# Graph network on one core: the places of 16 steps in one load, a ring of 24 one-hot rows, packed limits for DVE

### Which function is being tuned?

```python
def _rgcn_layer(x, src, dst, edge_type, w_rel, root, bias):
    N = x.shape[0]
    seg = dst * NUM_REL + edge_type
    xs = x[src]
    sums = jax.ops.segment_sum(xs, seg, num_segments=N * NUM_REL)
    cnt = jax.ops.segment_sum(jnp.ones(seg.shape, x.dtype), seg, num_segments=N * NUM_REL)
    mean = (sums / jnp.maximum(cnt, 1.0)[:, None]).reshape(N, NUM_REL, -1)
    return jnp.einsum('nrd,rdo->no', mean, w_rel) + x @ root + bias

edge_type = jnp.argmax(msg[:, 16:-16], axis=1)
h = jnp.maximum(_layernorm(x), 0.0)
h = jax.nn.relu(_rgcn_layer(h, src, dst, edge_type, w_rel1, root1, b1))
x = x + _rgcn_layer(h, src, dst, edge_type, w_rel2, root2, b2)
```

### Which lines change?

PE loads the places of 16 steps at once, ahead of the first of them, where it loaded those of the next quad after a quad's second matmul. The one-hot ring has 24 rows; its tensor has 28, and the last 16 of them are also `dT`, so DVE waits at the fourth quad until the last products of the first stage are made. DVE's two limits for a unit are packed into 16 bits, and one load brings those of two units. The number of matmuls, one-hot rows, gathers and bytes stays.

```diff
+LOAD = 16
+LOADS = -(-STEPS // LOAD)
...
-O_RING = 12
+O_RING = 24
+O_OWN = 12
...
-        dT = sb("dT", [P, 2, GROUP])
+        one_hot = sb("one_hot", [P, O_OWN + 2 * K, P])
+        dT = one_hot[:, O_OWN:, :].rearrange("p (a k) n -> p a (k n)", a=2)
         outr = sb("outr", [P, 3, K, C])
-        one_hot = sb("one_hot", [P, O_RING, P])
...
-            def one_hots(layer, q):
+            def one_hots(layer, q, word):
                 if q % 3 == 0:
                     u = q // 3 if layer == 0 else UNITS - 1 - q // 3
-                    need, clear = ((need_up, clear_up), (need_down, clear_down))[layer]
-                    groups = dve.value_load(need[0:1, u:u + 1], min_val=1, max_val=AG)
-                    fours = dve.value_load(clear[0:1, u:u + 1], min_val=1, max_val=BANKS)
-                    dve.wait_ge(S["ready"][layer], groups)
+                    if word is None or u % 2 == layer:
+                        word = dve.value_load(hold[0:1, layer, u // 2:u // 2 + 1], min_val=0, max_val=(1 << 31) - 1)
+                    held = word >> (16 * (u % 2))
+                    dve.wait_ge(S["ready"][layer], held & 255)
                     alone(dve, S["dve_ticks"])
-                    dve.wait_ge(S["clear"][layer], fours)
+                    dve.wait_ge(S["clear"][layer], (held >> 8) & 255)
                     alone(dve, S["dve_ticks"])
-                wait(dve, S["added"][layer], q - 2)
+                if q == O_OWN // 4:
+                    for h in range(2):
+                        dve.wait_ge(S[("M", "M2")[layer]][h], len((ITEMS1, ITEMS2)[layer]))
+                wait(dve, S["added"][layer], q - O_RING // 4 + 1)
...
-            def places_of(layer, q):
-                sq = q if layer == 0 else QUADS - 1 - q
+            def places_of(u):
                 _, at = nc.values_load_multi_w_load_instructions(
-                    step_at[0:1, 4 * sq:4 * sq + 4, :].rearrange("p s v -> p (s v)"), engines=[mybir.EngineType.PE],
-                    min_val=0, max_val=(4 * RING - 1) * C, skip_runtime_bounds_check_because="places modulo 32")
+                    step_at[0:1, LOAD * u:LOAD * u + LOAD, :].rearrange("p s v -> p (s v)"),
+                    engines=[mybir.EngineType.PE], min_val=0, max_val=(4 * RING - 1) * C,
+                    skip_runtime_bounds_check_because="places modulo 32")
                 return at
             def adds(layer):
-                after = places_of(layer, 0)
+                u = None
                 for q in range(QUADS):
-                    at = after
-                    pe.wait_ge(S["hot"][layer], q + 1)
                     for n, (k, b, step) in enumerate(quad_steps(layer, q)):
-                        v = 2 * (step % 4)
+                        if step // LOAD != u:
+                            u = step // LOAD
+                            at = places_of(u)
+                        if n == 0:
+                            pe.wait_ge(S["hot"][layer], q + 1)
+                        v = 2 * (step % LOAD)
                         ins = T.matmul(sums[:, bass.ds(at[v + 1], C)], one_hot[:, b, :], eg_flat[:, bass.ds(at[v], C)],
                                        start=False, stop=False, skip_group_check=True)
-                        if n == 1 and q + 1 < QUADS:
-                            after = places_of(layer, q + 1)
                     ins.then_inc(S["added"][layer], 1)
```

More of the change, by code:

```diff
@@ L230, in build @@
         exists, power, two = carve(LAST), carve(LAST), carve(2)
+        need_up, need_down, clear_up, clear_down = (carve(UNITS, I32) for _ in range(4))
+        unit_two = carve(2 * (UNITS + 1), I32).rearrange("p (w u) -> p w u", w=2)
         again = Arena(cand_words)
@@ L245, in build @@
         starts = sb("starts", [1, 2], I32)
-        step_at = sb("step_at", [1, STEPS, 2], I16)
-        clear_up, clear_down = sb("clear_up", [1, UNITS], I32), sb("clear_down", [1, UNITS], I32)
+        step_at = sb("step_at", [1, LOADS * LOAD, 2], I16)
+        hold = sb("hold", [1, 2, (UNITS + 1) // 2], I32)
         done_at = sb("done_at", [1, 2, (BANKS + 1) // 3], I32)
-        need_up, need_down = sb("need_up", [1, UNITS], I32), sb("need_down", [1, UNITS], I32)
         free_up, free_down = sb("free_up", [1, AG - 1], I32), sb("free_down", [1, AG - 1], I32)
@@ L907, in step_places @@
                 own.done(V.tensor_copy(row_c[o], row_b[o]))
-                V.tensor_scalar(step_at[:, :, 0], row_c[o], float(C), None, ALU.mult)
+                V.memset(step_at[:, STEPS:, :], 0)
+                V.tensor_scalar(step_at[:, 0:STEPS, 0], row_c[o], float(C), None, ALU.mult)
                 own.done(V.tensor_copy(row_b[o], b_of[o]))
@@ L911, in step_places @@
                 own.done(V.tensor_copy(row_c[o], row_b[o]))
[L912 to L923, removed]
@@ L924, in step_places @@
-                V.tensor_scalar(clear_up[:, :], clear_up[:, :], 1.0, None, ALU.add)
-                own.done(V.tensor_scalar(clear_down[:, :], clear_down[:, :], -1.0, float(BANKS), ALU.mult, ALU.add))
+                V.tensor_scalar(step_at[:, 0:STEPS, 1], row_c[o], float(C), None, ALU.mult)
+                V.tensor_copy(need_up[o], units(row_a)[:, :, 11])
+                V.tensor_copy(need_down[o], units(row_a)[:, :, 0])
+                V.tensor_copy(clear_up[o], units(b_of)[:, :, 11])
+                own.done(V.tensor_copy(clear_down[o], units(b_of)[:, :, 0]))
@@ new lines, in step_places @@
+                V.tensor_scalar(need_up[o], need_up[o], 3, None, ALU.logical_shift_right)
+                V.tensor_scalar(need_down[o], need_down[o], 3, None, ALU.logical_shift_right)
+                V.tensor_scalar(clear_up[o], clear_up[o], 2, None, ALU.logical_shift_right)
+                own.done(V.tensor_scalar(clear_down[o], clear_down[o], 2, None, ALU.logical_shift_right))
+                V.tensor_scalar(need_up[o], need_up[o], 1.0, None, ALU.add)
+                V.tensor_scalar(need_down[o], need_down[o], -1.0, float(AG), ALU.mult, ALU.add)
@@ new lines, in step_places @@
+                V.tensor_scalar(clear_up[o], clear_up[o], 256.0, 256.0, ALU.mult, ALU.add)
+                V.tensor_scalar(clear_down[o], clear_down[o], -256.0, 256.0 * BANKS, ALU.mult, ALU.add)
+                own.done(V.memset(unit_two[o], 0))
+                V.tensor_tensor(unit_two[o, 0, 0:UNITS], need_up[o], clear_up[o], ALU.add)
+                own.done(V.tensor_tensor(unit_two[o, 1, 0:UNITS], need_down[o], clear_down[o], ALU.add))
+                pairs = unit_two[o].rearrange("p w (u n) -> p w u n", n=2)
@@ L927, in step_places @@
+                own.done(V.tensor_scalar(hold[:, :, :], pairs[:, :, :, 1], 16, None, ALU.logical_shift_left))
+                own.done(V.tensor_tensor(hold[:, :, :], hold[:, :, :], pairs[:, :, :, 0], ALU.bitwise_or))
                 dve.wait_ge(S["ends_T"], 1)
@@ L1002, in one_hots, with all_one_hots @@
                 ins.then_inc(S["hot"][layer], 1)
-            for q in range(QUADS):
-                one_hots(0, q)
+                return word
+            def all_one_hots(layer):
+                word = None
+                for q in range(QUADS):
+                    word = one_hots(layer, q, word)
+            all_one_hots(0)
             def residual(n):
@@ L1038, in _ @@
             dve.wait_ge(S["added"][0], QUADS)
-            for q in range(QUADS):
-                one_hots(1, q)
+            all_one_hots(1)
         @block.scalar
```

### What does the profiler show before the change?

One profiled execution on the slowest core, in us unless ns is written; L12 is line 12 of the kernel. 1 busy time (PEld: TensorE's weight loads), 2 busy tenths in 40 slices (PEclk: granted clock), 3 DMA queues, 4 the chain that ended last, 5 costly groups with the idle time before them and its releaser, 6 DMA issues.

```text
span 1659.6 us, 25553 instructions
## 1 busy us (share of the span) xinstructions
PE 1167.2 (70%) x6406; PEld 1015.1 (61%) x6406; DVE 894.0 (54%) x3216; ACT 709.7 (43%) x1773; POOL 824.0 (50%) x810
## 2 busy tenths in 40 slices
PE   0595777777796666676667788887766666666666
PEld 0364666777775655566556788777745555555555
DVE  6998999777744333433433565554423333333332
ACT  0595867999983222222222333332312222222221
POOL 0305887777155444353530777777447344443420
PEclk9997978999996555555665899988975555555565
DMA  7002666765433444332321666799825555333322
GB/s 190 20 1 77 181 180 199 243 196 172 136 108 118 153 153 153 117 99 92 98 87 73 190 204 202 219 311 303 277 86 163 149 143 149 103 97 92 90 76 76
DMA packets 211312, 239.58 MB, mean 144 GB/s; under 512 B 19120, under 2 KB 173162, under 8 KB 210922
## 3 DMA queue, kind: packets, MB, share of 16 engines
q1 hardware_dynamic: 185832, 185.99, 35.2%
q0 software_dynamic: 25344, 51.96, 12.5%
HBM read 139.20 MB, written 98.68 MB: 143 GB/s over the span
## 4 chain that ended last, share of the span: by engine, by line
PE 37%; issue 19%; POOL 8%; DMA 5%; DVE 0%; SPq 0%; ACT 0%; ACTq 0%; DVEq 0%; POOLq 0%
PE sums L1317 34%; POOL eg L567 8%; DMA xr<-pre 4%; PE sums L1197 2%; PE sums L1183 1%; DVE outr L1030 0%; DMA eg<-pre,src_pre 0%; DMA slots<-outr 0%; DMA pre<-acc 0%; SPq L370 0%; SPq L484 0%; DVE one_hot L1000 0%; ACT dT L1151 0%; ACT acc L1131 0%; DVE outr L1028 0%
## 5 line engine op out<-in xcount | busy, mean ns | idle before, releaser
L1317 PE MATMUL sums<-eg,one_hot 128*128 x2344 | 565.6, 417 | 279.0 <-issue 266.8
L1317 PEld LDWEIGHTS sums<-eg,one_hot 128*128 128x128 f32 x2344 | 487.5, 308 | 358.3 <-issue 358.3
L1000 DVE TENSOR_SCALAR one_hot<-n_no,near,inv 128x128 f32<-128x128 f32 x1172 | 328.5, 354 | 529.5 <-PE sums L1317 490.4
L567 POOL DMA_INDIRECT eg<-slots,place x392 | 373.2, 952 | 479.9 <-PE sums L1317 286.2
L1197 PE MATMUL sums<-w_all,dT 128*128 128x128 f32 (+1 forms) x2400 | 368.0, 307 | 87.6 <-ACT outr L1079 39.2
L1197 PEld LDWEIGHTS sums<-w_all,dT 128*128 128x128 f32 x2400 | 331.7, 205 | 120.1 <-issue 105.3
L1131 ACT ACTIVATE acc<-sums 128x512 f32<-128x512 f32 x196 | 117.0, 597 | 592.3 <-PE sums L1317 592.3
L567 POOL DMA_INDIRECT eg<-in_x,src_all x200 | 223.0, 1115 | 134.7 <-DVE src_all L743 70.6
L567 POOL DMA_INDIRECT eg<-pre,src_pre x200 | 208.6, 1043 | 115.4 <-issue 60.1
L1151 ACT ACTIVATE dT<-sums,b1c 128x512 f32<-128x512 f32 x150 | 95.6, 684 | 201.0 <-PE sums L1183 200.9
L1121 ACT ACTIVATE sums<-acc 128x512 f32<-128x512 f32 x196 | 116.7, 600 | 41.8 <-PE sums L1297 14.5
(11 more groups left out here) (198 smaller groups left out, 754.4 us busy)
## 6 DMA issues: line engine op xcount, KB each, us to landing
xr<-in_x SPq DMA_DIRECT2D x96, 512.0 KB, 5.0
slots<-outr SPq DMA_DIRECT2D x52, 512.0 KB, 3.3
pre<-acc SPq DMA_DIRECT2D x49, 512.0 KB, 2.9
out_rows<-acc SPq DMA_DIRECT2D x48, 512.0 KB, 3.3
pre<-outr SPq DMA_DIRECT2D x19, 512.0 KB, 3.7
acc<-pre SPq DMA_DIRECT2D x19, 512.0 KB, 5.3
xr<-pre SPq DMA_DIRECT2D x19, 512.0 KB, 7.8
spill<-outr SPq DMA_DIRECT2D x19, 512.0 KB, 4.9
```

The costliest lines, as they stand in the source:

```text
L567: pool.indirect_dma_start(eg[:, e % 4, k, :], None, table, bass.IndirectOffsetOnAxis(ap=rows[:, K * e + k:K * e + k + 1], axis=0)).then_in ...
L1000: ins = V.tensor_scalar(one_hot[:, b, :], n_no[:, :], near[:, step:step + 1], inv[:, step:step + 1], ALU.is_equal, ALU.mult)
L1317: ins = T.matmul(sums[:, bass.ds(at[v + 1], C)], one_hot[:, b, :], eg_flat[:, bass.ds(at[v], C)], start=False, stop=False, skip_group_chec ...
```

### What were the times without the change?

| what | value |
|---|---|
| median of three runs | 1662.78 us |
| the profiled execution | 1661.63 us, span 1659.6 us |
| PE busy | 1167.2 us (70%) |
| DVE busy | 894.0 us (54%) |
| ACT busy | 709.7 us (43%) |
| POOL busy | 824.0 us (50%) |
| chain that ended last | PE 37%, issue 19%, POOL 8%, DMA 5% |
| of it by line | adds (L1317) 34%, gathers (L567) 8%, `xr` from DRAM 4% |

### Did it help?

The edit cost 3.7% of the run time.

The change made the kernel slower: 1723.43 us (1721.24 to 1726.41, four runs) against 1661.44 us, a ratio of 1.0374 with a 95% interval of 1.0347 to 1.0402. That is 62 us more, where 128 us less were forecast.

A forecast was written before the change was run, and what follows sets the result against it. The prediction took PE, and its feeding by loads of places, to bound the adding stages: 119 us less idle gives about 1544 us, and 10 us from the clock leads to 1535 us, 8 times in 10 between 1450 and 1615.

The forecast's parts named there:

- The step that a load costs the hole that it leaves in PE's work, 0.91 us: Adding stages: each PE hole was read as one load of places, 266.8 us of issue idle over 2 x 147 loads.
- The estimate of 2.0 us for a load of 16 steps, 148 us in all: Adding stages: 2 x 37 loads at 2.0 us each, 148 us in place of 267, so 119 us less.
- the case named against the forecast, 3.94 us a load: Adding stages: load cost grows with its words, plus 0.3 us for lost lead; 292 us, kernel at 1687 us.
- The clock, counted at 10 us of gain: Last stage, granted 0.58: busier PE gets more fast quads and shorter steps, 10 us in the likeliest case.
- DVE as no limit: Adding stages: DVE's set of four takes 1.11 us of a quad's 2.5 to 3.6 and waits for PE.
- the ring and the packed limits as worth almost nothing: Adding stages: since DVE is not the limit, the deeper ring and packed limits alone should gain almost nothing.
- GpSimd as the limit once PE gets fast, at 491 us for both layers: Both layers: if the clock gain comes in full, 392 gathers limit at 491 us against 845 now, bounding the low end.

### Why was the prediction wrong?

The main cause: loading a 16-bit value into a PE register takes at least 0.235 us, however many one load fetches. The change fetches the same values in fewer loads, so it left the sum of the loads where it was (651 us before, 659 us after, added up over the trace). PE's sequencer, the part of the engine that fills registers and issues the adds, does the two one after the other, and it needed 43 us more between the loads (202 us before, 245 after). Together that is 50 of the 62 us that the time rose by; the other 12 lie before, between and behind the adding stages.

- **The step that a load costs the hole that it leaves in PE's work, 0.91 us.** This is the step that failed. The hole is what is left of a load after PE has worked off the adds that were queued when it began. The load itself took 1.92 us in the median and up to 3.51 us, 2.2 us in the mean; the 267 us of idle time that the prediction divided by the count of loads were less than half of the 651 us that the loads took. The trace of the kernel before already had these records under the line of the load; only PE's idle time was read.
- **The estimate of 2.0 us for a load of 16 steps, 148 us in all.** It took 8.76 us in the median, and the holes alone came to 437 us. Even the case named against the forecast, 3.94 us a load, was far too small. The cost grows in proportion: 1.914, 3.782 and 7.524 us at the least for 8, 16 and 32 values of 16 bits, and 0.27 to 0.28 us a value in the mean of each.
- **What fewer loads lose.** A load is covered by the adds that wait in PE's queue. With four steps to a load some 6 records of adds (two to a step) started while a load ran, most of what was issued since the load before. With 16 steps it was 17 records in 69 of 74 loads. The sequencer issued the first 13 steps 0.13 us apart and the last three at 0.37 to 0.43 us, PE's own pace: it had to wait until PE worked off what was queued before the load could begin. So one load of 8.8 us was covered once, in place of four of 2.2 us each, and 16 steps took 3.3 us (median) between two loads where four times 0.6 us had done. With 8 steps to a load, and all else of the change kept, the time between loads went down to 184 us and the kernel to 1639.7 us, against 1662.8 before the change and 1723.4 with 16.
- **The clock, counted at 10 us of gain.** It did rise, from a granted 0.58 to 0.69 in the second adding stage, and the adds were busy for 122 us less. None of it came back, because PE was not what the stage waited for: its idle time rose by 178 us.
- **DVE as no limit, and the ring and the packed limits as worth almost nothing.** The first half held: DVE waited for PE before and after (490 and 533 us). With four steps to a load and the ring, the limits and the load's new place kept, the kernel took 1679.1 us against 1662.8, so together they cost about 16 us rather than nothing. In that run the loads added up to 16 us more at the same median; which of these parts does it is open.
- **GpSimd as the limit once PE gets fast, at 491 us for both layers.** This held where the load got short. With the same change but 32-bit values in the table the load of 32 values took 2.64 us, the kernel 1310.7 us against 1663.0, and the adds of both layers 489 us of busy and idle time, with the gathers as the largest part of the chain that ended last (26% of the span). The gathers took 378.6 us there and 112.8 us of issue between them, 491 us as counted.

The idea behind the prediction, that loads of places set the pace of the adding stages, was right, and the run with 32-bit values shows how much hung on it: 352 us. The change cut the number of loads, and the cost hung on the number of values and on their width.

The Trainium skill, in "Runtime: NRT & Kernel Launch", section "Instruction fetch mechanics", puts a load of registers from HBM at about 200 ns a register "even for bulk". The table here lies in SBUF. For its 16-bit values this case's 235 ns is close to that; for 32-bit values the runs here show far less, 2.127 us at the least for 32 of them, 0.07 us each.

### What carries over to other kernels?

Before thinning out loads into registers, read how long one lasts from the sequencer's records of its line, and not from the idle time behind it, which shows only what the queued work did not cover. Ask whether the cost is per load, per value or by the width of a value, and compare loads that differ in one of these alone. In the trace before, a load of a single 32-bit value took 0.30 us and one of eight 16-bit values 1.92 us: that is a hint, but it leaves open whether count or width makes the difference. Here the width did: a table of 32-bit values in place of 16-bit ones took the kernel from 1723 to 1311 us, with twice the bytes.

When the sequencer sits through a load, only the work issued behind it keeps the engine going. Of 4, 8 and 16 steps to a load, 8 were best here, about as many as PE still had to work off when a load began (17 records, 8.5 steps).

### What did the runs show of the hardware?

- A load of 16-bit values took at least 0.235 to 0.239 us a value for 8, 16 and 32 values. A load of 32-bit values took at least 1.102 us for 16 and 2.127 us for 32, so under 0.07 us each.
- More bytes can take less time: 32 values in 128 bytes were loaded in 2.64 us, 32 values in 64 bytes in 8.76 us (medians).
- PE ran 17 records of adds (8.5 steps) while a load held its sequencer, in 69 of the 74 loads of the kernel after, and the sequencer's last three steps before a load came at PE's own pace.
- Loads of one size differ in length. With 8 values each third load was longer: 2.5 to 3.5 us beside 1.9 in the kernel before. With 16 values of 16 bits a good half took 4.2 us and more, beside 3.8. What falls into the longer loads is open.
